# Key tiles of two chunks in one step, denominators repeated from ones, reciprocals back by a broadcast DMA and an ACT copy

## The diff under test

Two chunks now share a pair of steps. Step c takes one key tile of each chunk (c and c+2 in tiles of 128, by a stride), so that a bank collects over two steps. In `ps_n` (now two banks) the output rows are laid out by chunk, head and half of the head's 64 columns; chunk 1 has its halves exchanged, so that bank b scaled can be added over chunks and one swap by DMA per pass puts the rows right. Denominators of two chunks and two heads come from a matmul with ones, each repeated over 32 rows. Every two steps these are saved, spread by DMA and inverted, written to DRAM, read back with a partition broadcast, and copied by ScalarE into the bank that the denominators came from, where VectorE reads them. The selector matmul and the high and low parts are gone. `ex` has 4 slots in place of 3, `num` 8 in place of 9, `ctx` 2 in place of 3. The place of the mask work among the steps is another table. At the end of the loop the last pairs are inverted from PSUM by VectorE, the last in two halves, and the output projection takes the unsummed parts, with a weight of exchanged rows.

```diff
-EXS = LEAD + 1
+EXS = 4
+PAIRS = NC // 2
+NG0 = NIT0 * PAIRS
+DIRECT = NG0 - 3
-MASKS = ((2, 0, 1, 1, 1, 1, 1, 1), (1, 0, 1, 0, 1, 1, 0, 1),
-         (1, 1, 0, 1, 1, 0, 1, 1), (1, 0, 0, 0, 0, 0, 1, 0), (0, 1, 0, 1, 0, 1, 0, 1), (0, 1, 0, 0, 1, 1, 0, 0))
+MASKS = ((2, 0, 1, 1, 1, 1, 1, 1), (1, 0, 1, 0, 1, 0, 1, 0), (1, 0, 1, 0, 1, 0, 1, 1),
+         (1, 0, 0, 0, 1, 0, 1, 0), (0, 0, 1, 0, 1, 0, 1, 0), (1, 0, 0, 0, 1, 0, 1, 0), (0, 0, 1, 0, 1, 0, 0, 0))
@@ SyncE
+            def spread(G):
+
+                sp.wait_ge(inverted, G + 1)
+                if G:
+                    sp.wait_ge(rec_in, 64 * G)
+                    sp.wait_ge(rec_put, G)
+                sp.dma_start(d["rec"].rearrange("q (i e) -> (q i) e", i=RE), den_t[:, :]).then_inc(rec_out, 16)
+                sp.wait_ge(rec_out, 16 * (G + 1))
+                for q in range(4):
+                    sp.dma_start(rec[q * 32:(q + 1) * 32, :], d["rec"][q, :].partition_broadcast(32)).then_inc(rec_in, 16)
+            def swap(it):
+                sp.wait_ge(added, it * ADDS + ADDS - 1)
...
+                for k in range(2):
+                    sp.dma_start(ctx[half(k), it % 2, :], chunks[half(1 - k), 1, :]).then_inc(swapped, 16)
@@ TensorE
             def weigh(it, c):
+                for b in range(2):
+                    if c % 2 == 0 and g:
+                        pe.wait_ge(num_saved, g - 1 + b)
+                    for k in range(2):
+                        for h in range(2):
+                            q, e = (k * 2 + h) * 32, h * DH + (b ^ k) * 32
+                            mm = pe.matmul(ps_n[q:q + 32, b, :], vt[:, it % 2, key_tile(c, k), e:e + 32],
+                                           ex[:, g % EXS, k, h, :], start=(c % 2 == 0), stop=(c % 2 == 1),
+                                           tile_position=(0, q))
+            def total(G):
+                for k in range(2):
+                    for h in range(2):
+                        q = (k * 2 + h) * 32
+                        mm = pe.matmul(ps_d[q:q + 32, :], held.ones[:, 0:32], pair_sum[:, (2 * G + k) % PSS, h, :],
+                                       start=True, stop=True, tile_position=(0, q))
-            def broadcast(g, dst):
-                pe.matmul(dst, sel[:, g % 2 * 2 + g % HC // 2, :], rec[:, g // HC % 2, :], start=True, stop=True).then_inc(spread, 1)
@@ TensorE, a step
-                    old = g0 + c - LAG
-                    if old >= 0:
-                        pe.wait_ge(rec_moved, (old // HC + 1) * 32)
-                        pe.wait_ge(scaled, old)
-                        broadcast(old, ps_r[:, :])
                     if ahead:
                         pe.wait_ge(clipped, g0 * 2 + 2 * (c + 1) + 2)
                         score(nit, nc_, 1)
...
                     weigh(it, c)
                     if c % 2:
+                        G = (g0 + c) // 2
+                        pe.wait_ge(summed, 2 * G + 2)
+                        if G:
+                            pe.wait_ge(den_saved, min(G, DIRECT + 1))
+                        if G >= 2:
+                            pe.wait_ge(scaled, 2 * min(G - 1, DIRECT))
...
+                        total(G)
@@ VectorE, after each clip of a step
+                        if step == 2 * (NG0 - 1):
+                            if t == 0:
+                                invert_rows(NG0 - 2)
+                        elif c % 2:
+                            if t == 0 and step >= 3 and (step - 3) // 2 <= DIRECT:
+                                invert((step - 3) // 2)
+                            if step >= 5:
+                                G = (step - 5) // 2
+                                if G < DIRECT:
+                                    dve.wait_ge(rec_put, G + 1)
+                                    scale(G, t, ps_d[:, :])
@@ VectorE, the end
+            invert_last(0)
+            scale_last(0)
+            for b in range(2):
+                add_late(b)
+            invert_last(1)
+            scale_last(1)
@@ ScalarE
+            def put_rec(G):
+
+                act.wait_ge(den_saved, G + 2)
+                act.wait_ge(rec_in, 64 * (G + 1))
+                nc.scalar.copy(ps_d[:, :], rec[:, :]).then_inc(rec_put, 1)
...
                     if g < NIT0 * NC:
                         exp(g, 1)
+                    if c % 2:
+                        save_num(step // 2, 1)
+                    elif step >= 4 and step // 2 - 2 < DIRECT:
+                        put_rec(step // 2 - 2)
@@ GpSimd
+            def pair_up(G, k):
+                u = 2 * G + k
+                pool.wait_ge(probs, 4 * G + 3 + k)
+                if u >= PSS:
+                    pool.wait_ge(den_done, (u - PSS) // 2 + 1)
+                nc.gpsimd.tensor_tensor(pair_sum[:, u % PSS], ex[:, 2 * G % EXS, k], ex[:, (2 * G + 1) % EXS, k],
                                         ALU.add).then_inc(summed, 1)
```

More of the change, by code:

```diff
@@ L132, in stage_layer0 @@
     den_t = s.sb("den_t", [P, IB // RE])
[L133 to L137, removed]
+    rec = s.sb("rec", [P, IB])
+    chunks = s.sb("chunks", [P, 2, IB])
+    ctx = s.sb("ctx", [P, 2, IB])
+    xin, hb, y = (s.sb(n, [P, TI, F]) for n in ("xin", "hb", "y"))
     hnorm = s.sb("hnorm", [P, 2, NT])
@@ L143, in stage_layer0 @@
     ps_s = s.ps("ps_s", [P, TPC, 2, IB])
[L144 to L152, removed]
+    ps_n = s.ps("ps_n", [P, 2, IB])
+    woS = adjt[:, :, :, :].rearrange("p s t i -> p (s t i)")[:, 0:F].bitcast(F32)
     ex_flat = ex[:, :, :, :, :].rearrange("p r t h i -> p (r t h i)")
@@ L178, in ctx_of @@
     def ctx_of(it):
-        return ctx[:, it % 3, :]
+        return ctx[:, it % 2, :]
     def hT_of(ib, kc):
@@ L191, in stage_layer0 @@
     x_in = sems("x0", "x1", "x2", "x3")
-    wk_in, wv_in, wq_in, wo_in = sems("wk", "wv", "wq", "wo")
-    ident_in, small_in, w1_in, bo_in, wq_scaled, sel_made, rows_in, bias_made, rows_clear = sems(
-        "ident", "small", "w1", "bo", "wqs", "selm", "rows", "bias", "clear")
+    wk_in, wv_in, wq_in, wo_in, wo_swapped_in = sems("wk", "wv", "wq", "wo", "wos")
+    ident_in, small_in, w1_in, bo_in, wq_scaled, bias_made = sems("ident", "small", "w1", "bo", "wqs", "bias")
     adj_in = sems("adj0", "adj1")
@@ L221, in nodes, with key_tile, slot_tiles, weighed @@
         return ap[n * IB:(n + 1) * IB, :].rearrange("(t p) f -> p t f", p=P)
[L223 to L228, removed]
+    def key_tile(c, k):
+        return c // 2 * 2 * TPC + k * TPC + c % 2
+    def slot_tiles(ap, c):
+        return ap[:, key_tile(c, 0):key_tile(c, 1) + 1:TPC, :]
+    def weighed(g):
+        return g // 2 * 3 + (3 if g % 2 else 1)
+    def num_slot(G, b):
+        return num[:, (2 * G + b) % NS, :]
+    def add_count(G, b):
+        return G // PAIRS * ADDS + (max(G % PAIRS, 1) - 1) * 2 + b + 1
     masks, g = {}, FIRST_MASKS
@@ L297, in _ @@
             load_x(0)
-            for dst, w, sem in ((wkT, "wkT", wk_in), (wvT, "wvT", wv_in), (wqT[:, :, :], "wqT", wq_in), (woT[:, :, :], "woT", wo_in)):
+            for dst, w, sem in ((wkT, "wkT", wk_in), (wvT, "wvT", wv_in), (wqT[:, :, :], "wqT", wq_in)):
                 sp.dma_start(dst, d[w].rearrange("(c p) f -> p c f", p=P)).then_inc(sem, 16)
@@ L361, in _ @@
                         sp.dma_start(bo_row[:, :], d["bo"].partition_broadcast(P)).then_inc(bo_in, 16)
[L362 to L366, removed]
+                    step = it * NC + c
+                    if step >= 2 and c % 2 == 0 and (step - 2) // 2 <= DIRECT:
+                        gather((step - 2) // 2)
+                    if step >= 3 and c % 2 and (step - 3) // 2 <= DIRECT:
+                        spread((step - 3) // 2)
+                    if it and c == NC - 2:
+                        swap(it - 1)
                     if it == NIT0 - 2 and c == 3:
@@ L411, in project_k @@
                 pe.wait_ge(wk_in, 16)
-                for pair, dst in enumerate((ps_n, ps_d)):
+                for pair, dst in enumerate((ps_n[:, 0, :], ps_d[:, :])):
                     if b:
@@ L416, in project_k @@
                         pe.wait_ge(h_saved, KC * b + kc + 1)
-                        mm = pe.matmul(dst[:, :], wkT[:, kc, pair * P:(pair + 1) * P], hT_of(b, kc),
+                        mm = pe.matmul(dst, wkT[:, kc, pair * P:(pair + 1) * P], hT_of(b, kc),
                                        start=(kc == 0), stop=(kc == KC - 1))
@@ L447, in weigh @@
             def weigh(it, c):
[L449 to L455, removed]
@@ L457, in total @@
-            def total(it, c):
-                for cc in (c - 1, c):
-                    for h in range(2):
[L461 to L465, removed]
+                g = it * NC + c
@@ new lines, in weigh @@
+                for k in range(2):
+                    pe.wait_ge(probs, 2 * g + k + 1)
+                for b in range(2):
+                    if c % 2 == 0 and g:
+                        pe.wait_ge(num_saved, g - 1 + b)
+                    for k in range(2):
+                        for h in range(2):
```

(180 more changed lines are left out.)

154 lines of the change are left out of this document (68 added, 86 removed).

## The computation

```python
q, k, v = (h @ Wq.T + bq), (h @ Wk.T + bk), (h @ Wv.T + bv)    # heads: B, H, N, Dh
kc = k.reshape(B, H, Nc, CHUNK, Dh)                            # 8 chunks of 256 keys
vc = v.reshape(B, H, Nc, CHUNK, Dh)
scores = clip(einsum('bhnd,bhjcd->bhnjc', q, kc) / sqrt(Dh), -10.0, 10.0)
scores = where(mask == 0, -10.0, scores)
attn = softmax(scores, axis=-1)                # within each chunk of 256 keys
ctx = einsum('bhnjc,bhjcd->bhnd', attn, vc)    # the chunks are summed
out = ctx @ Wo.T + bo + h                      # then a layer norm with gamma and beta
```

## The kernel as it stood

| | before |
|---|---|
| median time, us | 608.48 (607.73 to 670.22, 3 runs) |
| the profiled execution's own time, us | 606.28 |
| its span, us | 604.0 |
| busy PE / DVE / ACT / POOL, share of the span | 94% / 83% / 53% / 47% |
| 40 us from 210: PE, DVE, ACT, POOL busy, us | 39.81, 33.99, 31.06, 32.55 |
| granted TensorE clock in that stretch | 1.00 |

### Profiler output for the unedited kernel

The page is one execution under the profiler, slowest core; times in us unless marked ns, Lnnn a source line. Parts: engine busy times, 40 slices in busy tenths (PEclk is TensorE's granted clock), DMA queues, the critical chain, the costliest instruction groups (busy, mean ns, idle before and its releaser), DMA issues. The chain is left out here.

```text
span 604.0 us, 10336 instructions; the slowest of 8 cores (601.7 to 604.0 us)
## 1 busy us (share of the span) xinstructions
PE 568.0 (94%) x3854; PEld 213.7 (35%) x3854; DVE 500.9 (83%) x659; ACT 322.2 (53%) x563; POOL 282.2 (47%) x188
## 2 busy tenths in 40 slices
PE   3999999999999999999999999897999999999975
PEld 2663223223233333333233333473333333323311
DVE  4557788998997897778985577876999999999994
ACT  1555787677775768766776747247971201201201
POOL 1303647777778888678987588620000200200201
PEclk9999999999999999999999999998999999999998
DMA  7631433223230114210030000620810020020011
GB/s 213 156 98 29 128 117 83 71 74 108 74 105 4 27 51 106 70 42 3 4 105 8 2 20 10 135 72 2 168 43 1 1 71 1 2 69 2 2 35 36
DMA packets 34682, 35.46 MB, mean 59 GB/s; under 512 B 8888, under 2 KB 25144, under 8 KB 34632
## 3 DMA queue, kind: packets, MB, share of 16 engines
q1 hardware_dynamic: 34632, 34.79, 21.5%
HBM read 29.82 MB, written 4.23 MB: 56 GB/s over the span
## 5 line engine op out<-in xcount | busy, mean ns | idle before, releaser
L694 DVE SCALAR_TENSOR_TENSOR ex<-ps_s,mask_log 128x1024 f32<-128x1024 f32 x128 | 155.0, 1217 | 44.9 <-PE ps_s L443 44.4
L1096 POOL TENSOR_TENSOR pair_sum<-ex 128x1024 f32<-128x1024 f32 x63 | 149.7, 2377 | 87.4 <-ACT ex L924 53.0
L924 ACT ACTIVATE ex<-ex 128x1024 f32<-128x1024 f32 x128 | 135.3, 1057 | 74.3 <-DVE ex L694 74.0
L443 PE MATMUL ps_s<-qT,kT 64*128 64x512 f32 x512 | 141.1, 620 | 4.0 <-DVE ex L694 3.6
L1312 PE MATMUL ps_n<-pr,hT 128*32 128x512 f32 x1024 | 123.6, 599 | 0.2
L452 PE MATMUL ps_n<-ex,vt 128*32 128x512 f32 x1024 | 123.1, 598 | 0.0
L1391 DVE SCALAR_TENSOR_TENSOR pr<-rho,tau,m 128x1024 f32<-128x1024 f32 x96 | 120.8, 1325 | 0.0
L1574 POOL TENSOR_TENSOR fill<-whall,einv 128x512 f32<-128x512 f32 x8 | 14.0, 1764 | 168.4 <-DVE einv L1415 168.4
L443 PEld LDWEIGHTS ps_s<-qT,kT 64*128 64x128 f32 x512 | 51.2, 185 | 67.7 <-issue 38.6
L1325 PE MATMUL ps_d<-pr,vrep 128*32 128x512 f32 x480 | 62.3, 593 | 4.5 <-DVE pr L1391 4.5
L1109 POOL TENSOR_TENSOR ctx<-ctx,num 128x512 f32<-128x512 f32 x44 | 58.0, 1319 | 13.4 <-DVE num L716 13.0
(11 more groups left out here) (170 smaller groups left out, 554.9 us busy)
## 6 DMA issues: line engine op xcount, KB each, us to landing
adjt<-in_adjT SPq DMA_DIRECT2D x32, 512.0 KB, 3.9
ex<-in_x SPq DMA_DIRECT2D x4, 512.0 KB, 9.4
kT<-s_er SPq DMA_DIRECT2D x1, 2048.0 KB, 14.0
rho<-s_er SPq DMA_DIRECT2D x2, 1024.0 KB, 12.7
xo<-s_x SPq DMA_DIRECT2D x4, 512.0 KB, 10.6
out<-eb SPq DMA_DIRECT2D x8, 256.0 KB, 2.3
xin<-in_x SPq DMA_DIRECT2D x3, 512.0 KB, 6.1
s_x<-y SPq DMA_DIRECT2D x3, 512.0 KB, 3.6
```

What stands on the lines that cost most here:

```text
L443: mm = pe.matmul(ps_s[:, t, h, :], kT[half(h), it % 2, jt * P:(jt + 1) * P], qT[half(h), it % 2, :], start=True, stop=True)
L694: dve.scalar_tensor_tensor(out=ex[:, g % EXS, t, :, :], in0=ps_s[:, t, :, :], scalar=-LIM, in1=mask_log[:, it // KC % 2, c * TPC + t, :].u ...
L924: nc.scalar.activation(e, e, ACT.Exp).then_inc(probs, 1)
L1096: nc.gpsimd.tensor_tensor(pair_sum[:, g % PSS], ex[:, g % EXS, 0], ex[:, g % EXS, 1], ALU.add).then_inc(summed, 1)
```

## A guess before measuring

The prediction took TensorE to bound the attention loop. From 608.5 us it took 18 for the selector matmul, added 5 for work off TensorE and took 5 behind the loop: 590.5, predicted as 591 us, range 581 to 605.

## On the chip

The edit cost 11.9% of the run time.

| | before | after |
|---|---|---|
| median time, us | 608.11 (606.79 to 670.22, 4 runs) | 680.82 (679.77 to 684.62, 4 runs) |
| ratio to before, 95% interval | | 1.119 (1.111 to 1.128) |
| span of the profiled execution, us | 604.0 | 678.0 |
| TensorE busy, us | 568.0 | 581.1 |
| first to last exponent of the loop, us | 323.4 | 393.4 |

The kernel became 72.7 us slower. The spans differ by 74.0 us: 70.0 lie in the attention loop and 5.3 between the loop and the second layer, and the loop begins 1.3 us earlier. The second layer takes 189.4 us in both.

What follows compares the result with a forecast made beforehand.

Steps and rivals of the forecast that it cites:

- What is added lies off TensorE: Attention loop: added copy, saves and three transfers fall on VectorE and ScalarE, which have slack; 5 us of gain taken away.
- The gather at 0.5 us for each reciprocal: Attention loop: the gather already held VectorE 0.5 us at each reciprocal (3.5 us in 7), now with twice as many reciprocals.
- The selector matmul, 18 us less: Attention loop: dropping TensorE's selector matmul saves 0.32 us a step over some 57 steps, 13 to 28 us, likely 18.
- Behind the loop, 5 us less: After the loop: a half reciprocal of about 1.7 us, one scaling and the unsummed projection replace most of 12.2 us.
- The strongest way to the other side, 621 us: Attention loop: reciprocals return through DRAM after the copy's turn, ScalarE stands, 1 us per pair over 29 pairs; slower 0.07.
- TensorE sets the pace: Attention loop: TensorE bounds it, as scores waited only 1.4 us for clips in 150 us; a step takes about 5.2 us.
- the new table of masks would keep the clips from holding the scores: Attention loop: masks on even steps leave odd ones to the scaling, keeping small the scores' wait for clips, 0.35 us before.

## Afterwards

### Why the prediction was wrong

**The main cause.** The kernel became 72.7 us slower because TensorE waits, ahead of 28 of its 32 groups of denominators' matmuls, for VectorE to have read the reciprocals of an older pair out of the same PSUM bank: 62.0 us in 28 waits, and half the clock behind 13 of them. The wait closes a ring: new denominators, save, gather, reciprocal, scalings, new denominators. With the reciprocal moved behind the scalings and the denominators' matmul moved behind the next step's scores, the kernel took 607.3 and 611.8 us in place of 680.8, with nothing of the change undone: the shared bank, the copy and all transfers were still there. Each of two single edits to the ring gave back about 40 us: the reciprocal behind the scalings in VectorE's order alone (638.4 us), and the save of the denominators ahead of the exponents in ScalarE's order alone (637.7 and 641.9 us).

**"What is added lies off TensorE", for 5 us: this step failed.** The prediction counted the added copy, saves and transfers by how busy VectorE and ScalarE are, found slack, and took 5 us for what would reach TensorE all the same. The bank that the copy goes to is also the target of TensorE's next denominators, so the work off TensorE was put on its path by a buffer. What counts then is not the busy time of an engine but the time from the denominators to the last scaling in program order: 12.96 us in the round from 235.06 to 248.02 us of the span, where two steps took 10.3 us before. The term was 5 us. The loop became 70.0 us longer, with the clock's share in it, and the gain that the prediction set against the term did not show. A filler of 14 transposes ahead of each wait brought the clock back and won 8 us of that (672.6 us).

**The gather at 0.5 us for each reciprocal: mis-sized.** VectorE waited 26.7 us at 30 reciprocals, 0.9 us each on average and 1.3 us at the 20 that waited. Over the whole loop before it was 8.5 us at 15. Saving the denominators ahead of the exponents took VectorE's wait to 3.8 us. The scalings stood behind this wait, and through them TensorE. The Trainium skill ("PSUM — Partial Sum Buffer", Engine vs sequencer instructions) calls VectorE's queue strict FIFO; the trace agrees, since the scaling at 245.53 us begins only behind the reciprocal at 245.35, though its own reciprocals had been put in the bank by 243.2.

**The selector matmul, 18 us less: not seen in the time.** It is gone, but nothing of it reaches the end while a ring sets the period. In the kernel at 607.3 and 611.8 us, where the ring is open, TensorE did 188 score instructions in the 120 us from 170 us, against 176 in the kernel before, with the same side work and 117.5 us busy in both. At 8 score instructions a step that is 5.1 us a step in place of 5.45, an estimate from these counts of some 0.35 us for each selector matmul; the prediction had 0.32. So the size seems right where TensorE is full. It is lost elsewhere: the loop as a whole still took 324.0 us against 323.4, with 13.9 us in 12 waits of TensorE for clips where the kernel before had 3.6, and a granted clock of 0.96 in some stretches. That these waits come from the round trip, for which ScalarE waited 44.8 us in that kernel, is argued from its waits and not shown by a run.

**Behind the loop, 5 us less: it became 5.3 us more** (46.2 against 40.9 us from the last exponent to the second layer). The prediction had one half reciprocal, one scaling and an unsummed projection in place of a full reciprocal and a sum. It left out that the last pair but one is inverted whole as well, which puts 3.36 us on VectorE ahead of the end, and that TensorE then runs at a low clock. After, the timeline has

```profile
444.89 3.36 DVE L715 RECIPROCAL den_rows<-bank 128x512 f32<-128x512 f32 x1 [1.94 <-PE bank L489]
...
454.74 1.75 DVE L721 RECIPROCAL bank<-bank 128x256 f32<-128x256 f32 x1
454.96 2.05 PE L507 MATMUL ps_s<-woT,num 128*128 128x256 f32 x4 [3.43 <-DVE num L709]
...
460.05 1.75 DVE L721 RECIPROCAL bank<-bank 128x256 f32<-128x256 f32 x1
```

so VectorE spends 6.86 us on reciprocals where it spent 3.36 before, and TensorE's granted clock was 0.56 from 456 to 461 us, where the stretches behind the loop before had 1.00. A half reciprocal takes 1.75 us, and about 1.7 was assumed; it was one term of several. How much each of the others cost was not tried by a run.

**The strongest way to the other side, 621 us: right side, wrong wait.** The prediction gave 0.07 to a slower kernel, and had ScalarE stand before the copy for reciprocals that come late through DRAM. In the changed kernel ScalarE stood there once, for 2.3 us. This wait became real only when the ring was opened. The 621 us does not come out of its terms either: 29 us on top of 590.5 is 619.5, and with the gain of 18 us lost as well it is 637.5. The step that TensorE sets the pace was right for the kernel before. That the new table of masks would keep the clips from holding the scores came true in the changed kernel (0.5 us), where TensorE stood elsewhere, and not in the one with the ring opened (13.9 us).

### What to carry to other kernels

When a change lets a second use into a buffer of the engine that sets the pace, follow the ring from that engine's write, through every instruction that stands ahead of the reader in each engine's program order, back to its next write, and compare it with the period; slack in busy time says nothing about it. An instruction that waits for a DMA belongs behind the work that the pacing engine needs, and a matmul that waits for another engine belongs behind matmuls that don't. If all engines are less busy after a change, look for the one wait that they have in common.

### What the runs showed of the hardware

- The clock of TensorE fell to half behind short waits, as to 0.69 and then 0.50 in the 4 us from 248 us, behind 2.7 us of idle time. Of the changed kernel's 28 waits for the scaling, the 12 of 1.2 to 1.6 us had a granted clock of 1.00 in the 6 us behind them. Of the 16 of 2.1 us or more, 13 had 0.50 to 0.76, and three, of 2.2, 2.7 and 2.9 us, had 1.00. The kernel before, with no such waits, had 1.00 throughout the loop.
- VectorE's multiplication of 128x512 took 0.65 us with one input in PSUM, and 1.22 to 1.34 us on average with both in SBUF while GpSimd worked. A copy by ScalarE into PSUM and two such multiplications took 0.59 and 1.3 us, against 2.4 us or more for two out of SBUF, so the copy is the cheaper way where ScalarE has room.
- One of the two mask instructions took 1.57 us on average, against 0.86, when GpSimd's sums were free to run beside it; the other stayed at 1.2 us.
- A broadcast of a row to 32 partitions out of DRAM (64 KB) landed in 2.0 us (median), and four such issues took SyncE 1.7 us. The gathers of 2 KB landed in 1.7 us and the writes of 8 KB in 2.5 us, so between 2 and 64 KB the size hardly counted. The Trainium skill ("DMA: Bandwidth & Descriptors", Anatomy of one DMA — SWDGE (gpsimd) path) gives a fixed part of about 2.0 us to DMAs on the path that GpSimd issues. The ones here were issued by SyncE, and took about as long.
